# A vision tower on one core: last norms in another order, feed-forward on half rows, router in column groups, a shorter search

**Profiler page.** One profiled execution on the slowest core, in us unless ns is written; L12 is line 12 of the kernel. 1 busy time (PEld: TensorE's weight loads), 2 busy tenths in 40 slices (PEclk: granted clock), 3 DMA queues, 4 the chain that ended last, 5 costly groups with the idle time before them and its releaser, 6 DMA issues.

```text
span 645.7 us, 11927 instructions
## 1 busy us (share of the span) xinstructions
PE 539.6 (84%) x4513; PEld 451.1 (70%) x4513; DVE 447.3 (69%) x1476; ACT 269.2 (42%) x749; POOL 166.3 (26%) x143
## 2 busy tenths in 40 slices
PE   2698995999998399699998998999838879998875
PEld 2465554999988288577787887888725668667765
DVE  2356563656658968936989889889699786057676
ACT  3354140031320042248657757856816604433330
POOL 6011014000000500505335344343416103401164
PEclk9989697999997779689999999999967979999898
DMA  8975101400000000000020030000000000000027
GB/s 179 183 157 140 39 2 39 79 1 1 1 1 2 0 1 3 0 1 2 2 59 2 1 60 1 2 18 2 2 1 1 1 1 2 1 0 2 0 51 151
DMA packets 35620, 19.14 MB, mean 30 GB/s; under 512 B 33736, under 2 KB 34056, under 8 KB 35560
## 3 DMA queue, kind: packets, MB, share of 16 engines
q1 hardware_dynamic: 34376, 17.87, 13.1%
q0 software_dynamic: 288, 0.27, 0.3%
q10 hardware_dynamic: 896, 0.20, 0.2%
HBM read 11.45 MB, written 3.21 MB: 23 GB/s over the span
## 4 chain that ended last, share of the span: by engine, by line
PE 58%; DVE 22%; ACT 12%; issue 4%; DMA 2%; SPq 1%; DVEq 0%; ACTq 0%
PE PS L655 8%; ACT XTB L991 7%; PE PS L629 7%; PE PS L647 6%; PE PS L731 6%; PE PS L869 6%; DVE POS L1326 4%; ACT UC L947 4%; PE PS L859 4%; PE PS L550 3%; PE PS L562 3%; PE PS L704 3%; PE PS L742 3%; DVE BIG L1318 2%; PE PS L539 2%
## 5 line engine op out<-in xcount | busy, mean ns | idle before, releaser
L1155 POOL TENSOR_TENSOR BIG<-BIG,XTB 112x512 f32<-112x512 f32 x56 | 71.7, 1280 | 126.0 <-ACT XTB L991 126.0
L1326 DVE BATCH_NORM_STATS2 POS<-BIG 112x6 f32<-112x64 f32 x672 | 92.9, 211 | 15.4 <-POOL BIG L1155 14.5
L991 ACT ACTIVATE XTB<-PS,ZT 112x64 f32<-112x64 f32 x448 | 96.0, 392 | 3.0 <-PE PS L655 2.6
L704 PE MATMUL PS<-IDENT,BIG 112*128 112x112 f32 x392 | 58.7, 292 | 40.4 <-DVE BIG L1370 24.5
L704 PEld LDWEIGHTS PS<-IDENT,BIG 112*128 112x128 f32 x392 | 44.9, 157 | 51.9 <-DVE BIG L1370 36.4
L947 ACT COPY UC<-PS 128x448 f32<-128x448 f32 x84 | 54.5, 726 | 57.1 <-PE PS L704 57.0
L655 PE MATMUL PS<-SWD,UC 128*112 128x128 f32 x448 | 68.2, 285 | 1.1 <-ACT XTB L991 1.1
L936 ACT ACTIVATE UC<-XS,BIAS 128x784 f32<-128x784 f32 x24 | 22.6, 947 | 94.2 <-DVE XS L1291 94.2
L655 PEld LDWEIGHTS PS<-SWD,UC 128*112 128x112 f32 x448 | 53.4, 176 | 8.1 <-ACT XTB L991 1.7
L869 PE MATMUL PS<-R,XS 128*112 128x128 f32 x448 | 55.0, 284 | 3.4 <-DVE BIG L1483 3.4
L869 PEld LDWEIGHTS PS<-R,XS 128*112 128x112 f32 x448 | 53.4, 186 | 5.7 <-issue 4.9
(11 more groups left out here) (185 smaller groups left out, 850.3 us busy)
## 6 DMA issues: line engine op xcount, KB each, us to landing
XS<-in_x SPq DMA_DIRECT2D x16, 588.0 KB
XS<-R SPq DMA_DIRECT2D x8, 448.0 KB, 8.1
out<-BIG SPq DMA_DIRECT2D x14, 196.0 KB, 3.2
POS<-in_pos SPq DMA_DIRECT2D x1, 392.0 KB, 15.7
R<-in_L_ffn_w SPq DMA_DIRECT2D x4, 64.0 KB, 2.2
out<-BIG SPq DMA_DIRECT2D x2, 112.0 KB, 2.7
out<-BIG SPq DMA_DIRECT2D x2, 84.0 KB, 2.1
CM<-in_L_attn_Dm ACTq DMA_DIRECT2D x4, 32.0 KB, 10.0
```

The source lines that it names most:

```text
L704: last = nc.tensor.transpose(PS[:, b + n % 2, TT * g:TT * g + TT], T[:, k, 8 * h + 2 * g:8 * h + 2 * g + 2, :], IDENT[0:TT, 0:TT])
L991: ins = nc.scalar.activation(GEL[:, n % 2, CH * b:CH * b + CH], PS[0:TT, DIRECT_BANK[u], CH * b:CH * b + CH], ACT.Gelu, bias=ZT[:, s % 2, ...
L1155: g_.tensor_tensor(tv, tv, GEL[:, u % 2, :].rearrange("p (b c) -> p b c", b=8), ALU.add).then_inc(gel_used, 1)
L1326: ins = v_.bn_stats(ST[:, h, 8 * k + b, :], src[:, k, 8 * h + b, :])
```

**Old kernel.**

| what | us |
|---|---|
| median time | 649.83 |
| profiled execution, its own time | 647.63 |
| its span in the profile | 645.7 |
| TensorE busy | 539.6 (84%) |
| VectorE busy | 447.3 (69%) |
| ScalarE busy | 269.2 (42%) |
| GpSimd busy | 166.3 (26%) |

**Computes.**

```python
    # mixer: four layers of  y = gelu(scan(h)) + h ; h = _ln(y)
    h = _ln(h)
    return h @ Wout.T + bout
...
    # feed-forward on x = _layernorm(h)
    weights = (jnp.einsum('bsd,do->bso', x, wr) + br)[..., 0]
    k = max(1, int(CAPACITY * s))          # 392
    kk = k - 1 if k > 1 else 1             # 391
    _, idx = jax.lax.top_k(weights, k)
    sel = jnp.take_along_axis(x, idx[:, :kk][:, :, None], axis=1)
    h = jax.nn.gelu(jnp.einsum('bkd,dh->bkh', sel, w1) + b1)
    y = jnp.einsum('bkh,hd->bkd', h, w2) + b2
    y = y * w_sel[..., None]
    processed = jnp.zeros_like(x).at[batch_idx, sel_idx].set(y)
    return processed + x
...
    h = h + _L0_attn_ref(_layernorm(h), ...)
    h = h + _L0_ffn_ref(_layernorm(h), ...)
```

**Modification.** The second half's mixer norm comes before the first half's projection and last norm. `W1`, `W2` are held without zero blocks: an `up` product reads the 64 partitions of one image, a `down` product writes 64 columns of one image. The router writes column groups of 32. The search keeps its bounds in the ordered bit form, so that a round has fewer steps. ScalarE evicts all pairs' outputs; GpSimd adds the bias for all pairs and the residual for the even ones, VectorE the residual for the odd ones.

```diff
-LATE = NP - 2
-FIRST = 3
-ORDER = {(4, 1): (5, 0), (5, 0): (4, 1)}
+LATE = NP
+WHILE = [0, 0, 1, 2, 4, 7, 10]
+UP_BANK = (0, 1, 7)
...
             def up(g, q):
-                for s in range(2):
-                    n = 8 * g + 2 * q + s
-                    if n >= 4:
-                        pe.wait_ge(f_ev, n - 3)
...
-                    mm(PS[:, n % 4, 0:HN], W1[:, q, :], UC[:, g, HN * s:HN * s + HN],
+                r, s = q // 2, q % 2
+                for a, rows in enumerate(halves):
+                    n = 8 * g + 2 * q + a
+                    if n >= 3:
+                        pe.wait_ge(f_ev, n - 2)
...
+                    mm(PS[:, UP_BANK[n % 3], 0:HN], W1[rows, 128 * r:128 * r + 128], UC[rows, g, HN * s:HN * s + HN],
                        start=True, stop=True).then_inc(f_mm, 1)

             def down(g, s):
...
                 for k in range(4 * s, min(4 * s + 4, NT)):
-                    for q in range(4):
-                        last = mm(PS[0:TT, YB0 + s, 128 * (k - 4 * s):128 * (k - 4 * s) + 128],
-                                  HID[:, g % 2, q, TT * k:TT * k + TT], W2[:, q, :], start=(q == 0), stop=(q == 3))
+                    for a in range(2):
+                        c0 = 128 * (k - 4 * s) + 64 * a
+                        for r in range(2):
+                            last = mm(PS[0:TT, YB0 + s, c0:c0 + 64], HID[:, g % 2, 2 * a + r, TT * k:TT * k + TT], W2[:, r, :],
+                                      start=(r == 0), stop=(r == 1))
...
+            project(0, 0)
+            project(0, 1)
+            transposes(5, 1)
+            for k in range(2, NT):
+                project(0, k)
+            project(1, 0)
+            project(1, 1)
             transposes(6, 0)
...
             for q in range(4):
                 up(0, q)
-            for g in range(FIRST):
-                for part in range(4):
-                    pair(g, part)
-                if g == 0:
-                    transposes(5, 1)
-                    for k in range(NT):
-                        project(1, k)
+            done = 0
+            for k in range(2, NT):
+                project(1, k)
+                for i in range(done, WHILE[k]):
+                    pair(i // 4, i % 4)
+                done = WHILE[k]
             transposes(6, 1)
...
             for s in range(2):
-                for g in range(NP):
-                    last = mm(PS[:, 6 + s, 0:HN], WR[:, g, :, :].rearrange("p d b -> p (d b)"), UC[:, g, HN * s:HN * s + HN],
-                              start=(g == 0), stop=(g == NP - 1))
-            last.then_inc(r_mm, 1)
+                for e in range(2):
+                    for j in range(HP):
+                        last = mm(PS[32 * j:32 * j + 32, 4 + s, 0:HN], WR[:, 2 * j + e, :], UC[:, 2 * j + e, HN * s:HN * s + HN],
+                                  start=(e == 0), stop=(e == 1))
+                        if (s, e) == (1, 1):
+                            last.then_inc(r_mm, 1)
...
             for s in range(STEPS):
-                if s == STEPS - 1:
-                    last_norm(0)
                 norm(1 + s // 2, s % 2, T, lambda k: dve.wait_ge(gel_used, s * NT + k + 1), s // 2 + 1 == NL)
+            last_norm(0)
             last_norm(1)
...
             def radix(r):
-                link(v_.tensor_tensor(KEY[:, 0:1], PREF[:, 0:1], DIG[:, r:r + 1], ALU.bitwise_or))
-                threshold(KEY[:, 0:1])
-                link(v_.tensor_scalar(JUNK, WROW, KEY[:, 3:4].bitcast(F32), 0.0, ALU.is_ge, ALU.add, accum_out=CNT[:, 0:1]))
+                    link(v_.tensor_tensor(least, BITS, DIG[:, r:r + 1], ALU.bitwise_xor))
+                link(v_.tensor_scalar(JUNK, WROW, least.bitcast(F32), 0.0, ALU.is_ge, ALU.add, accum_out=CNT[:, 0:1]))
...
             def digit(r):
-                link(v_.tensor_scalar(PREF[:, 1:2], PS[:, 7, 0:1], -1.0, None, ALU.add))
-                if RADIX[r]:
-                    link(v_.tensor_scalar(PREF[:, 1:2], PREF[:, 1:2], RADIX[r], None, ALU.logical_shift_left))
-                link(v_.tensor_tensor(PREF[:, 0:1], PREF[:, 0:1], PREF[:, 1:2], ALU.bitwise_or))
+                    link(v_.tensor_scalar(KEY[:, 0:1], PS[:, 6, 0:1], -float(1 << RADIX[r]), None, ALU.add))
+                    link(v_.tensor_tensor(BITS, BITS, KEY[:, 0:1], ALU.bitwise_xor))
...
-            for g in range(4):
-                weighted(g)
-            y_out(LATE, 0)
-            weighted(4)
-            y_out(LATE, 1)
-            weighted(5)
-            finish(LATE)
-            for s in range(2):
-                y_out(NP - 1, s)
-                finish(NP - 1, 4 * s, 4 if s == 0 else NT)
+            for g in range(0, NP, 2):
+                weighted(g).then_inc(y_w, 1)
+                link(weighted(g + 1))
+                t = T[:, :, 2 * g + 2:2 * g + 4, :]
+                v_.tensor_tensor(t, t, RES[:, :, 2 * g + 2:2 * g + 4, :], ALU.add).then_inc(o_late, 1)
```

More of the change, by code:

```diff
@@ L46 @@
 BW = TT + 2 * GRID
-YB0 = 4
+YB0 = 2
 HALVES = 2 * NP
@@ L130, in tower @@
         RF = R[:, :, :, :].rearrange("p l q c -> p (l q c)")
-        W1 = RF[:, 0:512].rearrange("p (q m) -> p q m", q=4)
-        W2 = RF[:, 512:1024].rearrange("p (q m) -> p q m", q=4)
-        WR = RF[:, 1024:2048].rearrange("p (g d b) -> p g d b", g=NP, d=8)
+        W1 = RF[:, 0:256]
+        W2 = RF[:, 256:384].rearrange("p (r m) -> p r m", r=2)
+        WR = RF[:, 1024:1280].rearrange("p (g m) -> p g m", g=NP)
         SWS = sb("SWS", [CH, NL, LEVELS, CH])
@@ L164, in tower @@
         JUNK = CM[:, N:2 * N]
-        GTR = CM[0:NB, 2 * N:3 * N]
-        EQR = CM[0:NB, 3 * N:4 * N]
+        GTR = CM[:, 2 * N:3 * N]
+        EQR = CM[:, 3 * N:4 * N]
         KEY = sb("KEY", [128, 4], I32)
         CNT = sb("CNT", [128, 2])
-        PREF = sb("PREF", [128, 2], I32)
+        GRP = sb("GRP", [128, NB])
+        BITS = PS[:, 6, 8:9].bitcast(I32)
         WTOK = sb("WTOK", [TT, NT, NB])
@@ L183, in tower @@
         late_in = sem("late_in")
+        search_in = sem("search_in")
         mlp_in = sem("mlp_in")
@@ L402, in turned @@
                 return (2 * h + r) * NT
-            q, h = ORDER.get((r - 1, h), (r - 1, h))
-            return (q + 1) * UNITS + h * NT
+            return r * UNITS + h * NT
         def by_dve(r, h):
@@ L487, in _ @@
                         sp.dma_start(dst, src, allow_slow_non_contiguous=True).then_inc(wts_in, 16)
+            for d in range(8):
+                sp.dma_start(DIG[d:128:8, :], c_digit[NB * d:NB * d + NB, :]).then_inc(search_in, 16)
+                sp.dma_start(SUMM[d:128:8, 128:129], c_sum[NB * d:NB * d + NB, 128:129], allow_slow_non_contiguous=True).then_inc(search_in, 16)
             for l in range(NL):
@@ L494, in _ @@
             for s in halves:
[L495 to L505, removed]
+                sp.dma_start(W1[s, :], w1).then_inc(mlp_in, 16)
+            sp.dma_start(W2[:, :, :], w2.rearrange("(r p) m -> p r m", r=2)).then_inc(mlp_in, 16)
+            for i in range(NP // 2):
+                for g, done in ((2 * i, o_done), (2 * i + 1, o_late)):
+                    sp.wait_ge(done, i + 1)
+                    for a in range(2):
+                        sp.dma_start(out_v[:, :, 2 * g + a, :], T[:, :, 2 * g + a, :]).then_inc(stored, 16)
+            sp.wait_ge(stored, 16 * NB)
         @block.tensor
@@ L695, in transposes @@
                     b = 2
-                    if r >= 5 and h == 1:
-                        b = 6
-                        pe.wait_ge(w_ev, NT * (r - 4))
+                    if (r, h) == (6, 1):
+                        b = 4
+                        pe.wait_ge(w_ev, 2 * NT)
                     if k >= 2:
@@ L791, in project @@
                 evicted(pe, 5, h, k)
-                if w == 1:
-                    pe.wait_ge(tok_ev, 2 * UNITS + 51)
+                if w == 0:
+                    pe.wait_ge(zt_ev, STEPS)
                 if w >= 2:
@@ L798, in project @@
                 for g in range(HP):
-                    last = mm(PS[0:TT, 6 + w % 2, 128 * g:128 * g + 128], UC[:, HP * h + g, TT * k:TT * k + TT],
+                    last = mm(PS[0:TT, 4 + w % 2, 128 * g:128 * g + 128], UC[:, HP * h + g, TT * k:TT * k + TT],
                               WL[:, 2, :], start=True, stop=True)
@@ L819, in _ @@
                         taps(s + 1, feed[k], feed[k + 1])
-                    else:
-                        for unit in range(PROJECT[k], PROJECT[k + 1]):
-                            project(0, unit)
                 if not last_step:
@@ L828, in radix @@
                 pe.wait_ge(cnt_rd, r + 1)
-                mm(PS[:, 7, 0:1], SUMM[:, 0:128], CNT[:, 1:2], start=True, stop=True).then_inc(rad_mm, 1)
+                mm(PS[:, 6, 0:1], SUMM[:, 0:128], CNT[:, 1:2], start=True, stop=True).then_inc(rad_mm, 1)
             def masks():
                 pe.wait_ge(msk_rd, 1)
-                for v, row in enumerate((WROW[0:NB, :], GTR, EQR)):
+                for v, row in enumerate((WROW, GTR, EQR)):
```

(136 more changed lines are left out.)

44 lines of the change are left out of this document (14 added, 30 removed).

**After the run.** Change in run time: +6.2%.

| what | before, us | after, us |
|---|---|---|
| median time of the comparison | 645.31 (4 runs) | 684.6 (4 runs, 682.88 to 694.87) |
| profiled execution, its own time | 647.63 | 694.87 |
| its span in the profile | 645.7 | 693.0 |
| TensorE busy | 539.6 (84%) | 574.2 (83%) |
| VectorE busy | 447.3 (69%) | 435.0 (63%) |

The changed kernel is slower: ratio 1.0625, 95% interval 1.0483 to 1.0767. The execution that was profiled is 10 us longer than the median of its kernel, and the start of its router lies some 8 us later than in the best of the traces further down (558.15 against 549.77 us), so from this trace stretches behind the router's start are compared and no absolute positions.

The account below looks back on a forecast made before the run. ScalarE was to bind a pair at about 7.2 us; router near 540 us, search to 576, nine slots to 590, stores from 595 for 16 us gave an end near 612 us. Predicted 616 us, range 601 to 633.

Parts of the forecast that it names:

- The sum: From router near 540 us through search to 576, remaining slots to 590, stores from 595, end near 612 us.
- Ups were to halve, downs to take 1.7 to 2.5 us, a pair of images 7.2 us instead of 11.4, bound by ScalarE: Feed-forward: half rows overlap, downs keep their count at half the columns; eight gelus, two evictions and waiting make about 7.2 us.
- The router was to start near 540 us instead of 558.88: Before the router: about ten short parts, not three feed-forward pairs, stand ahead of the last transposes; start near 540 us.
- The last norm was to end 4 us earlier than before: VectorE's norms: second half's statistics start while gelus still arrive, so the last norm ends an estimated 4 us earlier.
- The router was to take 3 us by column groups: Router: falls from 10.81 us to about 3 us if column groups overlap.
- A search round was to take 2.5 us instead of 3.7: Search: four VectorE steps of about 0.2 us fewer, shorter TensorE parts; 13 slots of 2.5 us, ending near 576 us.
- The stores were to start behind the last bias add and take 16 us: Tail: all 3.2 MB leave from 595 us on, at about 205 GB/s with a full DMA share, 16 us.
- The prediction's adverse case: Feed-forward: no row-half or column-group overlap, downs at 109 ns; eight pairs take 91 us from 512 us, time 640 us.

Follow-up runs that it names:

- the best of the traces further down: Changed kernel plus dense products in the first two search gaps and around and between the mask products; 647.9 us, ratio 1.0054.
- The fills: Unused dense products added to the changed kernel: seven in the first two search gaps, 667.35 us; with eight more at the masks, 647.9 us.

**Why the prediction was wrong.**

The main cause of the measured outcome: TensorE's granted clock falls to 0.50 (1.2 GHz) at the start of the search and stays there for the remaining 100 us of products. In the unchanged kernel it fell in the search too, once and for some 3 us (0.91 and 0.75 in two windows of 5 us), and came back by itself. With the changed kernel's gaps filled by dense products whose results are unused, so that the clock is 1.00 to the last product, the time is 647.9 us instead of 684.6: 36.7 us, nearly the whole loss of 39.3 us (684.6 less 645.31). The ratio to the kernel before, measured again beside it, goes from 1.0625 to 1.0054.

Point by point:

- *No term for the clock.* The sum took every duration at the full clock from rows at the full clock. It made the products smaller and never asked what the granted clock of that stretch would be. This is the step that failed: TensorE's parts behind the router ran at 0.50, a large down part in 6.08 us and an up part in 4.00 us. What the engine did before the fall: two waits of 2.63 and 1.42 us around the first search round, with one half-row up part between (the kernel before waited as long in all, but 0.71, 1.71 and 1.71 us ahead of the first, fifth and ninth round). What it did while the clock stayed down: half-row ups, 64-column downs and one-column search products, busy all the time. What brought it back: eight products of 128 rows and 384 columns, or downs of 128 columns (656.6 us), or ups on 128 rows (655.18 us, one run), each tried alone. The Trainium skill, page TensorE: Matmul & The Clock Gate, section What's actually happening, says that the gate is set by how busy the engine has lately been. By the profile's busy time this trace does not agree: 20.00 of 20.00 us, and 0.50 all the same; so that column alone does not tell whether the clock will rise.
- *Ups were to halve, downs to take 1.7 to 2.5 us, a pair of images 7.2 us instead of 11.4, bound by ScalarE.* Wrong even at the full clock. In the kernel whose clock was held at 1.00 the chain of waits shows two downs of a pair and an up part:

```profile
517.42 3.10 PE PS L879 x32
...
521.44 1.51 PE PS L867 x6
522.97 0.92 PE PS L867 x2
523.89 2.50 PE PS L879 x24
```

  A large down is 3.10 us for 32 records, 97 ns each, where 128 columns took 109 ns: halving the columns saved a ninth. The weights of 112 columns are loaded for each record as before, and they set the pace now: the mask products, with as many weight columns and only 16 columns in place of 64, still take 93 ns a record (14 records in 1.30 us). The Trainium skill, page TensorE: Matmul & The Clock Gate, section LDWEIGHTS (loading the stationary operand), gives a load by its columns alone, P / 1.2 ns; for 112 columns that is an estimate of 93 ns. At the full clock the trace agrees with it as the distance from record to record, while a single load is shown there with 178 ns. An up part is 1.51 + 0.92 = 2.43 us instead of 2.64: two products do run at once, but the fourth of a part waits until ScalarE has emptied one of three banks. A pair is 2 x 2.43 + 3.10 + 2.50 = 10.5 us, not 7.2, and TensorE binds it.
- *The router was to start near 540 us instead of 558.88.* With the clock held it starts at 549.77 us, 9 us earlier than before, half of what was forecast. The last norm was to end 4 us earlier than before; it ended 4 us later, at 547.3 us against 543.1 (the forecast had put the latter near 541). VectorE was late because the projections it needs stand behind feed-forward parts in TensorE's order, and these parts were not the short ones that were counted on. The waits of that kernel from 510 to 550 us (us in total, times, longest), and the router in its chain:

```profile
DVE BIG L1457 <- PE PS L799: 16.7, 5, 6.9
...
549.77 2.84 PE PS L916 x32
```

- *The router was to take 3 us by column groups.* Right: 2.84 us, against 10.81 before.
- *A search round was to take 2.5 us instead of 3.7.* The rounds lost VectorE steps, as said, but TensorE's parts are what a round lasts: 2.9 us each from the second to the last at the full clock, against 3.8 before. The masks became longer, 3 x 1.46 us instead of 1.32 us at the full clock, since they are now ordinary float32 products from 128 rows instead of transposes from 16.
- *The stores were to start behind the last bias add and take 16 us.* Right in size: with the clock held 17.1 us from the first store to the end. What the sum left out is what the old tail hid. Before the change, the stores began 15 us ahead of the last product's end (the timeline of the kernel before, tail):

```profile
623.59 15.48 SPq L500 DMA_DIRECT2D out<-BIG  x12
...
628.14 10.53 PE L869 MATMUL PS<-R,XS 128*112 128x128 f32 x80 [3.39 <-DVE BIG L1483]
```

  In the changed kernel with its clock held:

```profile
617.79 5.28 PE L879 MATMUL PS<-R,XS 128*112 128x64 f32 x52
...
623.66 2.07 POOL L1182 TENSOR_TENSOR BIG<-BIG,BROW 112x896 f32<-112x896 f32 x1 [3.42 <-ACT BIG L1056]
625.69 9.85 POOL L1206 TENSOR_TENSOR BIG<-BIG 112x896 f32<-112x896 f32 x4
...
627.79 14.03 SPq L504 DMA_DIRECT2D out<-BIG  x16
```

  Its last product ends at 623.07 us, 15.6 us earlier than 638.67, but GpSimd adds all biases before the first residual, so that no store leaves before the last pair is multiplied: the tail behind the last product is 21.8 us instead of 7.0. SP's order adds to it. VectorE had finished three of its four odd pairs by 613.95 us, but SP issues the pairs in turn, and the first, which is GpSimd's, was ready only at 627.8 us. Of the 15.6 us gained, 14.8 are given back there; that is where the gain that the products did make went once the clock is taken out.
- *The way to miss it.* The prediction's adverse case, no overlap at all and downs of 109 ns a record, gave 640 us. The changed kernel at the full clock takes 647.9 us, near it by chance, since what that case rests on did not come: the column groups and the row halves did overlap, and the downs took 97 ns a record. The loss beyond that is the clock.

Left open: which property of the new products keeps the clock down (fewer rows, fewer columns, or the time that records wait for their weights). Either dense form alone ended it, so the runs do not separate these. The fills both closed the waits and added dense work, so it is not shown either which of the two kept the clock up. Moving GpSimd's residual adds ahead of its last bias adds, or letting the odd pairs' stores go first, was not tried.

**What to carry to other kernels.**

Read the granted clock of the stretch that a change acts on, and treat every wait that it leaves on TensorE as a possible fall. A kernel may come out of a fall with large products and stay in it with smaller ones, although both show TensorE busy all the time. Before shrinking a product, see what its record lasts for: where the weight load is nearly as long as the product, half the columns save little. And when the multiplies end earlier, look at what they were hiding behind them, here the stores.

**What the runs showed of the hardware.**

- The granted clock was 0.50 for 100 us with TensorE busy throughout. In another run it rose within a burst of eight products of 128 rows and 384 columns (7.6 us), and then held at 1.00 for some 20 us of the same products under which it had stayed low.
- A wait of 1.71 us of TensorE was followed by a fall of the clock ahead of the ninth search round of the kernel before, and by none ahead of the fifth.
- Making products larger made the kernel faster: 128-column downs, half of them zeros, took it from 684.6 to 656.6 us.
- Weight loads follow the granted clock: 32 records of the 64-column down took 3.10 us at 1.00 and 6.08 us at 0.50, 97 and 190 ns each, and a single load of 112 columns 178 and 307 ns.
- Sixteen products of the router in four column groups took 2.84 to 2.96 us where sixteen on the whole array took 10.81, nearly four times as long.
- The stores' full rate was 215 GB/s at a DMA share of 1.04 (one window of the tail with dense products in the first two gaps only), near the 205 GB/s that the forecast had worked out.
